# One of the four states of dt*x*B formed on GpSimd instead of VectorE in the first two quarters of a Mamba and mixture-of-experts layer

## The chip, the cores and the metric

The kernel runs on the 8 cores of one Trainium2 chip, one sequence of the batch on each core; the cores exchange nothing. The metric is the device time in microseconds of the slowest core. A core has five engines that run their own instruction streams and meet through semaphores: TensorE (PE in the profile), VectorE (DVE), ScalarE (ACT), GpSimd (POOL) and the queue engine SyncE (SP). DMAs are issued by SP and by GpSimd and move data between the main memory and the on-chip memory (SBUF). Matmul results lie in PSUM.

## The reference

For each sequence of 2048 tokens and 1024 channels, the layer adds the normalised output of a selective state-space block and then that of a mixture of experts:

```
xz = layernorm(x) @ in_proj_w;  x_, z = split(xz)
x_ = silu(causal_conv4(x_) + conv_b)
bcd = x_ @ x_proj_w                       # B (16), C (16) and one column for dt
dt = softplus(bcd[..., -1:] * dt_w + dt_b)
dA  = exp(dt[..., None] * A)              # (token, 2048 channels, 16 states)
dBx = (dt * x_)[..., None] * Bm[:, :, None, :]
h = dA_t * h + dBx_t;  y_t = sum over states of h * C_t      # over all tokens
y = (y + x_ * D) * silu(z) @ out_proj_w
x = x + layernorm(y)
x = x + layernorm(shared_expert(x3) + top-3 of 15 experts(x3))   # x3 = layernorm(x)
```

The change concerns dBx: for each channel and state it is the product of dt*x (one row per channel) and B (one row per state, the same for all channels).

## The kernel before, in words

The tokens go in four quarters of T = 512, the 2048 channels in 16 groups of 128 partitions, the 16 states in four bunches of 4. One *step* is one group and one bunch of one quarter: 4 x 16 x 4 = 256 steps (LAST), numbered in this order, so that `step // 4` is the group counted through (`s_`) and `step % 4` the bunch (`j`). In a step:

- ScalarE (`dtexp`, line 1420) forms dt once per group (L1431, L1432) and the four decays exp(dt*A) of the bunch into `av` (L1440, four instructions of 128x512).
- VectorE (`dbx`, line 1122) forms dt*x once per group into `wdt` (L1128, 128x512) and then dt*x*B of the four states in one instruction into `bv` (L1133, 128x2048). `brep` holds B of the quarter on all partitions.
- VectorE (`scans`, line 1136) runs the recurrence over the four states in one scan from `av` and `bv` into `hv` (L1143, 128x2056; two pad columns in front of each state carry the state of the quarter before).
- VectorE (`outer`, line 1148) copies the last column away (L1152) and multiplies `hv` by C, into the same half of `bv` that held dt*x*B (L1154, 128x2048).
- TensorE (`ysum`, line 1626) sums the four products into one PSUM bank with four matmuls (L1636). At the first bunch of a group it starts the bank with the D term (L1633), for which SP loads a small diagonal `dd` (L658). After the fourth, VectorE multiplies the bank by silu(z) (`yfin`, L1161).

`av` and `bv` have two halves, used by even and odd steps. VectorE's own order in step s is: scan of s, dt*x*B of s+1, copy and product with C of s, and every fourth step the `yfin` of the group before. So dt*x*B of step s+1 may overwrite its half of `bv` when TensorE has summed step s-1 (the semaphore `p_y`), and the scan of s+1 waits for that product (`v_dbx`), for the decays (`a_a`) and for the product with C of s (`v_hc`).

All other work (projections, convolution, the state-space output, norms, router, experts) is put between the steps by a plan: `make_plan` gives each piece a step number on TensorE, ScalarE, VectorE and GpSimd. An engine works its pieces in order of step, and waits of the pieces keep the data right. GpSimd (`pool_prog`, line 887) does no arithmetic in the kernel before; it issues DMAs in order of step: the last two in_proj weights of the first quarter (`load_first`, L892, one at step 0 and one at step 11, each when TensorE has done with the buffer), the conversion of w_out to bf16 in main memory (L966, at step 4, after the product with C of step 3), that of the expert weights, shared expert first (L972, every fourth step from step 9, each after the product with C of the step before), expert weights into SBUF (`load_e`), the indirect DMAs of the router's lists (`scatter`, L912, three each at steps 94, 96, 98 and 100, then later), of the tokens (`gather`, L902) and of the experts' results (`store_y`, L939; L944 for the shared expert). SP has its own list by steps, with the reload of B at the end of each quarter (`load_b`, line 670), which waits until the last products that read the old B are done.

Of the kernel before, what the change touches and what calls it, by code (L numbers as in the profile page):

```python
# [21 lines left out]
T = 512  # L22
# [8 lines left out]
NRT = 2 * NE  # L31
SHARED = NE * CAP
LAST = 256


KC = {}
# [102 lines left out]
def early(i):  # L139

    return UNITS[i].at[("w1", 0)] < LAST

# [188 lines left out]
def build_program():  # L331
# [38 lines left out]
    with st:  # L370
# [3 lines left out]
        def sem(name):  # L374
            return st.enter_context(nc.semaphore(name))
# [12 lines left out]
        def part(name):  # L388
# [17 lines left out]
        brep, crep = bcrep[:, 0], bcrep[:, 1]  # L406
# [4 lines left out]
        av, bv = abv[:, 0:2], abv[:, 2:4]  # L411
# [5 lines left out]
        wdt = ds[:, 3 * T:4 * T].bitcast(F16).rearrange("p (a n) -> p a n", a=2)  # L417
# [81 lines left out]
        d_br, d_cr = sems("d_br", 4), sems("d_cr", 4)  # L499
# [12 lines left out]
        v_x2, v_out, v_chain = sem("v_x2"), sem("v_out"), sem("v_chain")  # L512
        v_wdt, v_dbx, v_scan, v_hcp, v_hc, v_yf = (sem("v_wdt"), sem("v_dbx"), sem("v_scan"),
                                                   sem("v_hcp"), sem("v_hc"), sem("v_yf"))
        v_some = sem("v_some")
        v_rmx, v_msk, v_cw, v_slot = sem("v_rmx"), sem("v_msk"), sem("v_cw"), sem("v_slot")
        a_chain, a_fev, a_tev, a_cev = sem("a_chain"), sem("a_fev"), sem("a_tev"), sem("a_cev")
        a_n1, a_n2, a_n3, a_n4 = sem("a_n1"), sem("a_n2"), sem("a_n3"), sem("a_n4")
# [14 lines left out]
        def xs(q, g):  # L533
            return (16 * q + g) % XR
# [80 lines left out]
        def sp_prog(sy):  # L615
# [54 lines left out]
            def load_b(q, j):  # L670
                if q >= 1:
                    sy.wait_ge(v_dbx, 64 * (q - 1) + 60 + j + 1)
                elif j == 0:
                    sy.wait_ge(d_wxs, 64)
                sy.dma_start(brep[:, 4 * j:4 * j + 4, :],
                             scr_bc[q:q + 1, 4 * j:4 * j + 4, :].partition_broadcast(128)).then_inc(d_br[j], 16)
# [129 lines left out]
            for step in range(0, plan.end):  # L806
                s_, j_ = step // 4, step % 4
# [79 lines left out]
        def pool_prog(g):  # L887
            def load_first(n):
                if n >= 2:
                    g.wait_ge(p_f, od.f[od.unit_end[od.units[n - 2]]] + 1)  # L890
                    g.wait_ge(d_ws[n % 2], 16 * ((n - 2) // 2 + 1))
                g.dma_start(wr[:, n % 2, :], w_in[od.units[n][2]]).then_inc(d_wf[n % 2], 16)  # L892

            def gather(i, a):
                x = UNITS[i]
                k = routed_before(i)
                if k >= 0:
                    g.wait_ge(p_t, od.t[("mT", k, a)] + 1)
                g.wait_ge(v_x2, u_read(i))
                for slot in range(2):  # L900
                    g.wait_ge(d_x3s[slot], X3_VAL[last_of(od.xl, slot, 2 * x.half + 1)])
                g.indirect_dma_start(xg(a), None, scr_x3[x.half],  # L902
                                     bass.IndirectOffsetOnAxis(sinfo[:, x.half, 2 * x.expert + a, 0:1], 0)
                                     ).then_inc(d_xg[a], 16)

            def scatter(q, tb):
                h, b = q // 2, 4 * (q % 2) + tb
                if q == 0:
                    g.wait_ge(d_zi, 32)
                g.wait_ge(v_slot, q + 1)  # L910
                for k in range(3):
                    g.indirect_dma_start(scr_si[h], bass.IndirectOffsetOnAxis(sli[:, h, k, b:b + 1], 0),  # L912
                                         info[:, k, b, :], None).then_inc(d_sc, 16)
                if b == 7:
                    g.wait_ge(d_sc, 24 * 16 * (h + 1))
                    g.dma_start(sinfo[:, h], scr_si[h][0:NRT * 128, :].rearrange("(t p) c -> p t c", p=128)
                                ).then_inc(d_si, 16)
                    g.wait_ge(d_si, 16 * (h + 1))

            def load_e(i, m, piece):  # L920

                x, k = UNITS[i], before(i)
                if k >= 0:
                    if m == 0:
                        g.wait_ge(p_w1, 4 * k + 2 + 2 * piece)
                    else:
                        g.wait_ge(p_c, 4 * k + 2 + 2 * piece)
                if x.routed:
                    g.wait_ge(d_ce[1], 16 * 30)
                else:  # L930
                    g.wait_ge(d_ce[0], 32)
                g.dma_start(wbuf(x.buf, m, piece), scr_e[x.expert, m, piece]).then_inc(e_done(i, m, piece), 16)

            def store_y(i, rw):

                x = UNITS[i]
                g.wait_ge(a_cev, 4 * i + 2 + rw + 1)
                if x.routed:
                    g.indirect_dma_start(scr_y[x.half], bass.IndirectOffsetOnAxis(sinfo[:, x.half, 2 * x.expert + rw, 2:3], 0),  # L939
                                         ysc[:, rw, :], None, bounds_check=bound, oob_is_err=False  # L940
                                         ).then_inc(d_ys[rw], 16)
                else:
                    row = 256 * x.part + 128 * rw
                    g.dma_start(scr_y[x.half].rearrange("(t k) n -> t k n", k=4)[row:row + 128, 3, :],  # L944
                                ysc[:, rw, :]).then_inc(d_ys[rw], 16)

            bound = g.to_reg(4 * (L // 2) - 1)
            for mg in range(4):
                if mg == 1:

                    for n in range(2):
                        g.wait_ge(d_xt[n], 16)
                        g.wait_ge(d_wo3[n], 16)
                g.dma_start(w_first[:, mg, :], w_in[mg]).then_inc(d_wx[mg], 16)
            for n in range(2):
                g.dma_start(wr[:, n, :], w_in[od.units[n][2]]).then_inc(d_wf[n], 16)
            n_cast, n_first = 0, 2
            for step in range(0, plan.end):
                if n_first < 4 and step == od.step[od.unit_end[od.units[n_first - 2]]] + 1:
                    load_first(n_first)  # L960
                    n_first += 1
                if step == 4:
                    g.wait_ge(v_hc, step)
                    for hf in range(2):
                        for u in range(2):
                            g.dma_start(scr_out[hf, u], w_out[hf, u]).then_inc(d_wo, 16)  # L966

                if step % 4 == 1 and 8 < step and step not in (61, 65, 77, 81) and n_cast < 32:
                    e, wi = (15 + n_cast // 2) % 16, n_cast % 2
                    src = (s_w1, s_w2)[wi] if e == 15 else (e_w1, e_w2)[wi][e]  # L970
                    g.wait_ge(v_hc, step)
                    g.dma_start(scr_e[e, wi], src).then_inc(d_ce[n_cast >= 2], 16)  # L972
                    n_cast += 1
                for task in plan.pool.get(step, []):
                    if task[0] == "gather":
                        gather(task[1], task[2])
                    elif task[0] == "load":
                        load_e(*task[1:])
                    elif task[0] == "y":
                        store_y(*task[1:])  # L980
                    elif task[0] == "scatter":
                        scatter(task[1], task[2])


        def dve_prog(v):
# [136 lines left out]
            def dbx(step):  # L1122
                s_, j = step // 4, step % 4
                q, g = s_ // 16, s_ % 16
                if j == 0:
                    v.wait_ge(a_dt, s_ + 1)
                    v.wait_ge(a_sx, 4 * q + g // 4 + 1)
                    v.tensor_mul(wdt[:, s_ % 2, :], dtv[:, s_ % 2, :], xr[:, xs(q, g), :]).then_inc(v_wdt, 1)  # L1128
                    v.wait_ge(v_wdt, s_ + 1)
                v.wait_ge(d_br[j], 16 * (q + 1))  # L1130
                if step >= 2:
                    v.wait_ge(p_y, step - 1)
                v.tensor_mul(bv[:, step % 2, :, 2:T + 2], wdt[:, s_ % 2, :].unsqueeze(1).broadcast_to((128, 4, T)),  # L1133
                             brep[:, 4 * j:4 * j + 4, :]).then_inc(v_dbx, 1)

            def scans(step):

                v.wait_ge(v_dbx, step + 1)
                v.wait_ge(a_a, step + 1)
                if step >= 1:  # L1140
                    v.wait_ge(v_hcp, step)
                    v.wait_ge(v_hc, step)
                v.tensor_tensor_scan(hv[:].rearrange("p n t -> p (n t)"),  # L1143
                                     av[:, step % 2].rearrange("p n t -> p (n t)"),
                                     bv[:, step % 2].rearrange("p n t -> p (n t)"), 0.0,
                                     AL.mult, AL.add).then_inc(v_scan, 1)
# [864 lines left out]
```

## Time and profile before

| | us |
|---|---|
| time before, median of 3 runs | 2529.72 (2508.02 to 2581.08) |
| span of the profiled execution, core 4, slowest of 8 | 2525.0 |
| the listed time next above that span | 2529.72 |
| spans of all cores | 2493.9 to 2525.0 |
| VectorE busy | 1914.8 (76%) |
| ScalarE busy | 1568.9 (62%) |
| TensorE matmul busy | 1555.5 (62%) |
| GpSimd busy | 374.4 (15%) |

The times listed are not marked with the execution that was profiled; the span is the time between that execution's first and last instruction. The profile times are microseconds from the span's start unless marked ns. The steps run from 114.6 (scan of step 0) to 2082 (product with C of step 255); step 128, where the third quarter starts, begins at 1079.0. What stands ahead is the start (norm, projection and convolution of the first quarter), behind 2082 the tail (experts of the second half, combination, output). In a row of the windows, the five busy times are in the order TensorE matmul, TensorE weight load, VectorE, ScalarE, GpSimd, each with the count of instructions in brackets. In a row of lines, "128x2056 f16" is partitions x elements per partition. In a row of the timeline, a bracket at the end gives the engine's idle time just before and what ended it. Busy time of GpSimd is rough.

### The profile page before, as it was taken

To read this page: it belongs to the slowest core of one execution; us is meant where nothing else is said; L and a number is where in the kernel's file an instruction comes from. 1 tells how busy PE (TensorE), PEld (TensorE's weight loads), DVE (VectorE), ACT (ScalarE), POOL (GpSimd) and SP (SyncE) were. 2 spreads that over 40 slices of the span, in tenths; PEclk is the share of its full clock that TensorE was granted. 3 is DMA by queue.
4 is the path that set the end of the run, shared out by engine and by line. 5 is a ranking of instruction groups with operands and counts; after the bars stand their busy time and mean duration, and the time that the engine had idled before them with its cause. 6 is when DMAs were issued, how large, how long until landed. Compare 5 with 4: busy or idle time off the path is not lost.

```text
span 2525.0 us, 29195 instructions; the slowest of 8 cores (2493.9 to 2525.0 us)
## 1 busy us (share of the span) xinstructions
PE 1555.5 (62%) x7736; PEld 757.0 (30%) x7736; DVE 1914.8 (76%) x1558; ACT 1568.9 (62%) x2879; POOL 374.4 (15%) x302
## 2 busy tenths in 40 slices
PE   3624345455474655445646577657878767679995
PEld 1201111111132211112322243224444433246662
DVE  1286999999999999999799999989898993310003
ACT  5634865655688576647786687586677754244443
POOL 0000000000000500000005011001764420212220
PEclk9857577767787777667867788778999988889998
DMA  9497444443644556585723144243466637789975
GB/s 201 129 154 113 107 93 109 112 87 106 191 133 109 82 122 132 98 179 110 176 65 94 40 158 171 83 143 93 162 229 237 218 125 260 230 277 314 309 241 214
DMA packets 83119, 391.91 MB, mean 155 GB/s; under 512 B 21356, under 2 KB 30188, under 8 KB 55176
## 3 DMA queue, kind: packets, MB, share of 16 engines
q0 software_dynamic: 26272, 183.69, 31.5%
q1 hardware_dynamic: 56680, 206.28, 25.3%
q8 instruction: 70, 1.15, 0.2%
q14 instruction: 97, 0.79, 0.1%
HBM read 420.42 MB, written 123.64 MB: 215 GB/s over the span
## 4 chain that ended last, share of the span: by engine, by line
issue 33%; PE 24%; DVE 15%; DMA 13%; ACT 11%; another core or an unknown queue 2%; DVEq 1%; POOL 1%; SPq 0%; ACTq 0%; POOLq 0%
PE ps_y L1636 6%; DVE abv L1154 5%; PE ps_a L1665 5%; PE ps_c L1682 4%; DMA scr_y<-ysc,sinfo 4%; DVE hv L1143 4%; PE ps_f L1546 3%; ACT abv L1440 3%; PE ps_f L1584 2%; DMA bcrep<-scr_bc 1%; DMA wa<-scr_e 1%; DMA scr_x<-xt 1%; DMA wr<-scr_out 1%; PE ps_f L1560 1%
## 5 line engine op out<-in xcount | busy, mean ns | idle before, releaser
L1143 DVE TENSOR_TENSOR_SCAN hv<-abv 128x2056 f16<-128x2056 f16 x256 | 1136.6, 4440 | 49.6 <-ACT abv L1440 31.1
L1440 ACT ACTIVATE abv<-ds,kc 128x512 f16<-128x512 f16 x1024 | 654.4, 711 | 68.5 <-DVE hv L1143 49.8
L1636 PE MATMUL ps_y<-abv,km 128*128 128x512 f16 x1024 | 357.5, 484 | 503.6 <-DVE abv L1154 503.4
L1133 DVE TENSOR_TENSOR abv<-ds,bcrep 128x2048 f16<-128x2048 f16 x256 | 309.3, 1208 | 63.2 <-PE ps_y L1636 47.5
L1154 DVE TENSOR_TENSOR abv<-hv,bcrep 128x2048 f16<-128x2048 f16 x256 | 312.2, 1220 | 3.9 <-DMA bcrep<-scr_bc 3.9
L1636 PEld LDWEIGHTS ps_y<-abv,km 128*128 128x128 f16 x1024 | 102.7, 111 | 691.4 <-issue 647.9
L1546 PE MATMUL ps_f<-xlnT,wr 128*128 128x512 bf16 x896 | 250.9, 434 | 30.1 <-ACT zr L1322 16.0
L1682 PE MATMUL ps_c<-wa,hT 128*128 128x512 bf16 x800 | 197.1, 399 | 33.0 <-ACT hT L1406 16.8
L1028 DVE BATCH_NORM_STATS2 bst<-ps_f 128x6 f32<-128x512 f32 x6 | 4.2, 698 | 268.8 <-PE ps_f L1702 268.8
L1406 ACT ACTIVATE hT<-ps_a,b 128x256 bf16<-128x256 f32 x304 | 126.1, 470 | 126.0 <-PE ps_a L1665 125.2
L1633 PE MATMUL ps_y<-xr,dd 128*128 128x512 f16 x64 | 30.8, 482 | 233.3 <-DVE zr L1161 197.7
L902 POOL DMA_INDIRECT xgu<-scr_x,sinfo x60 | 99.1, 1652 | 463.7 <-PE ps_t L1643 305.1
L1665 PE MATMUL ps_a<-xgu,wa 128*128 128x256 bf16 x1216 | 146.6, 281 | 15.7 <-ACT xgu L1397 7.8
L972 POOL DMA_DIRECT2D scr_e<-e_w x30 | 15.2, 507 | 946.4 <-DVE abv L1154 946.4
L1546 PEld LDWEIGHTS ps_f<-xlnT,wr 128*128 128x128 bf16 x896 | 98.6, 111 | 175.8 <-issue 103.3
L1418 ACT ACTIVATE ysc<-ps_c,sinfo 128x512 bf16<-128x512 f32 x120 | 81.4, 686 | 108.2 <-PE ps_c L1682 61.1
L1665 PEld LDWEIGHTS ps_a<-xgu,wa 128*128 128x128 bf16 x1216 | 121.5, 101 | 42.0 <-issue 18.4
L1584 PE MATMUL ps_f<-wr,zr 128*128 128x512 bf16 x448 | 120.1, 429 | 8.7 <-DMA wr<-scr_out 7.3
L1682 PEld LDWEIGHTS ps_c<-wa,hT 128*128 128x128 bf16 x800 | 79.3, 102 | 135.0 <-issue 59.3
L1309 ACT ACTIVATE xr<-ps_f,kc 128x512 f16<-128x512 f32 x64 | 43.9, 686 | 119.7 <-PE ps_f L1560 119.7
L939 POOL DMA_INDIRECT scr_y<-ysc,sinfo x60 | 96.7, 1612 | 141.2 <-ACT ysc L1418 129.1
L912 POOL DMA_INDIRECT scr_si<-info,sli x48 | 104.7, 2182 | 41.4 <-DVE info L1096 27.7
(230 smaller groups left out, 1931.8 us busy)
## 6 DMA issues: line engine op xcount, KB each, us to landing
wa<-scr_e POOLq DMA_DIRECT2D x68, 1024.0 KB
scr_e<-e_w POOLq DMA_DIRECT2D x30, 2048.0 KB, 13.9
wr<-scr_in SPq DMA_DIRECT2D x24, 1024.0 KB, 8.3
bcrep<-scr_e SPq DMA_DIRECT2D x20, 1024.0 KB
bcrep<-scr_bc SPq DMA_DIRECT2D x32, 512.0 KB, 7.9
xt<-x SPq DMA_DIRECT2D x30, 512.0 KB, 5.0
wr<-scr_out SPq DMA_DIRECT2D x14, 1024.0 KB, 8.6
wa<-scr_e SPq DMA_DIRECT2D x12, 1024.0 KB
```

The source lines that it names most:

```text
L902: g.indirect_dma_start(xg(a), None, scr_x3[x.half], bass.IndirectOffsetOnAxis(sinfo[:, x.half, 2 * x.expert + a, 0:1], 0)).then_inc(d_xg[a ...
L912: g.indirect_dma_start(scr_si[h], bass.IndirectOffsetOnAxis(sli[:, h, k, b:b + 1], 0), info[:, k, b, :], None).then_inc(d_sc, 16)
L1133: v.tensor_mul(bv[:, step % 2, :, 2:T + 2], wdt[:, s_ % 2, :].unsqueeze(1).broadcast_to((128, 4, T)), brep[:, 4 * j:4 * j + 4, :]).then_in ...
L1143: v.tensor_tensor_scan(hv[:].rearrange("p n t -> p (n t)"), av[:, step % 2].rearrange("p n t -> p (n t)"), bv[:, step % 2].rearrange("p n ...
L1154: v.tensor_mul(bv[:, step % 2, :, 2:T + 2], hv[:, :, 2:T + 2], crep[:, 4 * j:4 * j + 4, :]).then_inc(v_hc, 1)
L1406: inst = s.activation(hT[:, hb, :], AB[c % 2][:, (hb % 2) * 256:(hb % 2 + 1) * 256], ACT.Relu, bias=b1[:, UNITS[i].expert, hb:hb + 1])
L1440: inst = s.activation(av[:, step % 2, n, 2:T + 2], dtv[:, s_ % 2, :], ACT.Exp, scale=k_a[:, g, 4 * j + n:4 * j + n + 1])
L1546: inst = t.matmul(ps[:], w[:, m, k, :], xlnT[:, k, :], start=(k == 0), stop=(k == 7))
L1584: inst = t.matmul(ps[:], zr[:, xs(q, g), tb * 128:(tb + 1) * 128], w[g // 8][:, g % 8, :], start=(g == 0), stop=(g == NG - 1))
L1636: inst = t.matmul(YB[:], k_eyh, bv[:, step % 2, n, 2:T + 2], start=False, stop=(j == 3 and n == 3))
L1665: inst = t.matmul(AB[c % 2][:, (hb % 2) * 256:(hb % 2 + 1) * 256], w[:, k, (hb % 4) * 128:(hb % 4 + 1) * 128], rows[:, k, :], start=(k == ...
L1682: inst = t.matmul(CB[rw][:], hT[:, k, rw * 128:(rw + 1) * 128], w[:, k, :], start=(k == 0), stop=(k == 7))
```

## The change

In steps 1 to 127 (the first two quarters; `GDBX = 128`) VectorE forms dt*x*B of three states (128x1536) and GpSimd that of the fourth (128x512), into the same half of `bv`. GpSimd's product of step s is issued two steps ahead in its list: those of steps 1 and 2 at its step 0, that of step s+2 at its step s, ahead of the DMAs that GpSimd issues in that step. It waits for dt*x of the group (`v_wdt`), for B (`d_br`), and for TensorE's sum of step s-2 (`p_y`). A new semaphore `g_dbx` counts these products. The scan of a step waits for it as well, so does the dt*x product that overwrites a half of `wdt`, and so does SP's reload of B. Step 0 and steps 128 to 255 are as before.

```diff
@@ -31,6 +31,7 @@
 NRT = 2 * NE
 SHARED = NE * CAP
 LAST = 256
+GDBX = 128
 
 
 KC = {}
@@ -512,7 +513,7 @@
         v_x2, v_out, v_chain = sem("v_x2"), sem("v_out"), sem("v_chain")
         v_wdt, v_dbx, v_scan, v_hcp, v_hc, v_yf = (sem("v_wdt"), sem("v_dbx"), sem("v_scan"),
                                                    sem("v_hcp"), sem("v_hc"), sem("v_yf"))
-        v_some = sem("v_some")
+        v_some, g_dbx = sem("v_some"), sem("g_dbx")
         v_rmx, v_msk, v_cw, v_slot = sem("v_rmx"), sem("v_msk"), sem("v_cw"), sem("v_slot")
         a_chain, a_fev, a_tev, a_cev = sem("a_chain"), sem("a_fev"), sem("a_tev"), sem("a_cev")
         a_n1, a_n2, a_n3, a_n4 = sem("a_n1"), sem("a_n2"), sem("a_n3"), sem("a_n4")
@@ -670,6 +671,7 @@
             def load_b(q, j):
                 if q >= 1:
                     sy.wait_ge(v_dbx, 64 * (q - 1) + 60 + j + 1)
+                    sy.wait_ge(g_dbx, min(GDBX - 1, 64 * (q - 1) + 60 + j))
                 elif j == 0:
                     sy.wait_ge(d_wxs, 64)
                 sy.dma_start(brep[:, 4 * j:4 * j + 4, :],
@@ -944,6 +946,17 @@
                     g.dma_start(scr_y[x.half].rearrange("(t k) n -> t k n", k=4)[row:row + 128, 3, :],
                                 ysc[:, rw, :]).then_inc(d_ys[rw], 16)
 
+            def dbx(step):
+                s_, j = step // 4, step % 4
+                q = s_ // 16
+                g.wait_ge(v_wdt, s_ + 1)
+                g.wait_ge(d_br[j], 16 * (q + 1))
+                if step >= 2:
+                    g.wait_ge(p_y, step - 1)
+                if step == 1:
+                    g.wait_ge(v_dbx, 1)
+                g.tensor_mul(bv[:, step % 2, 3, 2:T + 2], wdt[:, s_ % 2, :], brep[:, 4 * j + 3, :]).then_inc(g_dbx, 1)
+
             bound = g.to_reg(4 * (L // 2) - 1)
             for mg in range(4):
                 if mg == 1:
@@ -956,6 +969,9 @@
                 g.dma_start(wr[:, n, :], w_in[od.units[n][2]]).then_inc(d_wf[n], 16)
             n_cast, n_first = 0, 2
             for step in range(0, plan.end):
+                for ahead in range(1 if step == 0 else step + 2, step + 3):
+                    if ahead < GDBX:
+                        dbx(ahead)
                 if n_first < 4 and step == od.step[od.unit_end[od.units[n_first - 2]]] + 1:
                     load_first(n_first)
                     n_first += 1
@@ -1125,17 +1141,22 @@
                 if j == 0:
                     v.wait_ge(a_dt, s_ + 1)
                     v.wait_ge(a_sx, 4 * q + g // 4 + 1)
+                    if 2 <= s_ < GDBX // 4 + 2:
+                        v.wait_ge(g_dbx, min(GDBX - 1, 4 * s_ - 5))
                     v.tensor_mul(wdt[:, s_ % 2, :], dtv[:, s_ % 2, :], xr[:, xs(q, g), :]).then_inc(v_wdt, 1)
                     v.wait_ge(v_wdt, s_ + 1)
                 v.wait_ge(d_br[j], 16 * (q + 1))
                 if step >= 2:
                     v.wait_ge(p_y, step - 1)
-                v.tensor_mul(bv[:, step % 2, :, 2:T + 2], wdt[:, s_ % 2, :].unsqueeze(1).broadcast_to((128, 4, T)),
-                             brep[:, 4 * j:4 * j + 4, :]).then_inc(v_dbx, 1)
+                n = 3 if 1 <= step < GDBX else 4
+                v.tensor_mul(bv[:, step % 2, 0:n, 2:T + 2], wdt[:, s_ % 2, :].unsqueeze(1).broadcast_to((128, n, T)),
+                             brep[:, 4 * j:4 * j + n, :]).then_inc(v_dbx, 1)
 
             def scans(step):
 
                 v.wait_ge(v_dbx, step + 1)
+                if 1 <= step < GDBX:
+                    v.wait_ge(g_dbx, step)
                 v.wait_ge(a_a, step + 1)
                 if step >= 1:
                     v.wait_ge(v_hcp, step)
```

## Rows read from the trace of the kernel before

**Rows 1.** Windows: stretch, length, busy us by engine, TensorE clock, DMA share.
```profile
250.00:1072.00 822.00, 424.49 (x1513) 163.41 (x1513) 794.60 (x553) 554.87 (x980) 50.37 (x44) 0.72 0.50 114
1072.00:2082.00 1010.00, 670.66 (x3520) 342.48 (x3518) 925.53 (x677) 709.43 (x1338) 241.14 (x163) 0.83 0.48 143
```

**Rows 2.** Lines of VectorE, whole span: busy us, mean ns, idle before.
```profile
L1143 DVE TENSOR_TENSOR_SCAN hv<-abv 128x2056 f16<-128x2056 f16 x256 | 1136.6, 4440 | 49.6 <-ACT abv L1440 31.1 <-DVE abv L1154 0.7 <-issue 0.2
...
L1133 DVE TENSOR_TENSOR abv<-ds,bcrep 128x2048 f16<-128x2048 f16 x256 | 309.3, 1208 | 63.2 <-PE ps_y L1636 47.5 <-DVE ds L1128 15.6 <-DMA bcrep<-scr_bc 0.2
...
L1128 DVE TENSOR_TENSOR ds<-ds,xr 128x512 f16<-128x512 f16 x64 | 26.1, 407 | 49.8 <-ACT ds L1432 49.7
```

**Rows 3.** Timeline of VectorE from step 93: start us, duration us, line, operation.
```profile
826.38 4.44 DVE L1143 TENSOR_TENSOR_SCAN hv<-abv 128x2056 f16<-128x2056 f16 x1
830.74 1.20 DVE L1133 TENSOR_TENSOR abv<-ds,bcrep 128x2048 f16<-128x2048 f16 x1
...
831.93 1.22 DVE L1154 TENSOR_TENSOR abv<-hv,bcrep 128x2048 f16<-128x2048 f16 x1
833.25 4.44 DVE L1143 TENSOR_TENSOR_SCAN hv<-abv 128x2056 f16<-128x2056 f16 x1
837.60 1.20 DVE L1133 TENSOR_TENSOR abv<-ds,bcrep 128x2048 f16<-128x2048 f16 x1
...
840.12 4.44 DVE L1143 TENSOR_TENSOR_SCAN hv<-abv 128x2056 f16<-128x2056 f16 x1
...
845.12 1.23 DVE L1133 TENSOR_TENSOR abv<-ds,bcrep 128x2048 f16<-128x2048 f16 x1 [0.24 <-DVE ds L1128]
```

**Rows 4.** Timeline of GpSimd in the same stretch.
```profile
827.24 4.44 POOL L912 DMA_INDIRECT scr_si<-info,sli  x1 [3.96 <-DVE info L1096]
831.98 2.05 POOL L912 DMA_INDIRECT scr_si<-info,sli  x1 [0.30 <-issue]
834.33 4.12 POOL L912 DMA_INDIRECT scr_si<-info,sli  x1 [0.30 <-issue]
838.76 0.96 POOL L912 DMA_INDIRECT scr_si<-info,sli  x1 [0.30 <-issue]
...
841.29 4.04 POOL L912 DMA_INDIRECT scr_si<-info,sli  x1 [0.30 <-issue]
```

**Rows 5.** Lines of GpSimd: first row 0 to 1100, others 2090 to 2525.
```profile
L912 POOL DMA_INDIRECT scr_si<-info,sli x12 | 33.8, 2815 | 7.3 <-DVE info L1096 4.0 <-issue 3.3
...
L939 POOL DMA_INDIRECT scr_y<-ysc,sinfo x30 | 30.3, 1011 | 58.3 <-ACT ysc L1418 51.4 <-issue 6.8
...
L916 POOL DMA_DIRECT2D sinfo<-scr_si x1 | 1.7, 1687 | 2.9 <-DMA scr_si<-info,sli 2.9
```

**Rows 6.** Waits of VectorE, 250 to 1072: us in total, times, longest.
```profile
DVE hv L1143 <- ACT abv L1440: 6.6, 5, 2.1
```

**Rows 7.** Waits of all engines, 100 to 225: us in total, times, longest.
```profile
PE ps_y L1633 <- DMA dd<-scr_dg: 35.5, 1, 35.5
...
DVE abv L1133 <- PE ps_y L1636: 28.1, 1, 28.1
```

**Rows 8.** Timeline of GpSimd, SP and TensorE, 100 to 225.
```profile
143.13 2.00 POOL L966 DMA_DIRECT2D scr_out<-w_out  x4 [9.76 <-DVE abv L1154]
...
144.26 8.82 SPq L658 DMA_DIRECT2D dd<-scr_dg  x2
...
178.53 0.51 POOL L972 DMA_DIRECT2D scr_e<-s_w  x1 [33.40 <-DVE abv L1154]
...
220.53 0.54 POOL L892 DMA_DIRECT2D wr<-w_in  x1 [41.49 <-PE ps_f L1546]
...
221.35 3.61 PE L1546 MATMUL ps_f<-xlnT,wr 128*128 128x512 bf16 x16
```

**Rows 9.** DMA issues, 100 to 230: KB each, median us to landing.
```profile
wr<-w_in POOLq DMA_DIRECT2D x2, 1024.0 KB, 9.0
scr_e<-s_w POOLq DMA_DIRECT2D x1, 2048.0 KB, 29.8
```

## The prediction, made before the changed kernel was run

> **What bounds the kernel now.** I read four views in this order. First the windows: in the 822 us from 250 to 1072 VectorE is busy 795, ScalarE 555, TensorE 424 and GpSimd 50, and in the next 1010 us VectorE is still the fullest with 926 [rows 1]. So VectorE sets the pace of the 256 steps, and what the change adds to its chain in the first 128 is not caught up in the second half. Then the lines: a step is one scan of 4.44 us, one product dt\*x\*B (L1133) of 1.208, the small copy and the product with C (L1154), with a 128x512 product of 0.407 more in every fourth step [rows 2]. Then the order of time: the scans at 833.25 and 840.12 stand 6.87 apart, and the product with C ends at 833.15, 0.10 before the scan that waits for it [rows 3]. There is no hole in which a new wait could hide. Last, GpSimd, since the change gives it arithmetic.
>
> **How GpSimd lives beside VectorE.** It does no arithmetic before; what it has that reads SBUF is the indirect DMAs. In the tail, where VectorE is mostly idle, one takes 1.01 us; in the first 1100 us one takes 2.82 [rows 5]. Five of them show why. The one that starts at 827.24 ends at 831.68, and the scan beside it ended at 830.82. The next starts at 831.98 beside the product with C that ends at 833.15, and ends at 834.03. Those of 834.33 and 841.29 end at 838.45 and 845.33, after scans that ended at 837.69 and 844.56 [rows 3, 4]. Each of the four ends 0.76 to 0.88 after a VectorE instruction has ended, whatever it had waited; the one of 838.76, which starts as a product ends (838.80), takes 0.96. So GpSimd waits for VectorE's two-input instruction, gets in at its end, and does its work there. (Spans on GpSimd are rough, but the pattern repeats.) VectorE shows no delay, as the read there is short. The new product reads two operands during its whole length.
>
> **The rule against the change.** The Trainium skill, "SBUF — State Buffer", section "Who interferes with whom", says that a VectorE instruction with two SBUF inputs and a GpSimd instruction that reads SBUF exclude each other, and that the one that comes second is fully blocked until the first has finished. The trace agrees for GpSimd's side, with the four ends of 0.76 to 0.88 above; that VectorE is blocked for the whole of a GpSimd instruction no run here shows yet. By the rule the sum is the forecast's; by VectorE's undelayed rows alone it would be the hidden rival's below.
>
> **The change, part by part.**
>
> 1. *VectorE's product shrinks* from 2048 to 1536 columns in 127 steps (step 0 keeps four states). 1.208 for 2048 and 0.407 for 512 [rows 2] give 0.521 ns a column, so 512 columns are 0.267 us: 127 x 0.267 = -33.9 us.
>
> 2. *GpSimd's product of 512 columns.* It waits for TensorE to have summed step-2, as VectorE's does, so it is ready to run soon after the scan of step-1 has begun and then waits for that scan. At the scan's end it is there first and VectorE's own product waits behind it; in a step with j = 0 it needs dt\*x first and comes in one boundary later. In either place its length is added to VectorE's chain. No row shows a product on GpSimd. From below: the same product on VectorE, 0.41 [rows 2]. From above: GpSimd's longest instruction in the idle tail, 1.69 [rows 5]. I take the middle, 1.05, which is near GpSimd's 0.96 and 1.01 where nothing holds it. The Trainium skill, "GPSIMD Engine Reference", section 3.1, has 4497 ns for 2048 fp32 columns on GpSimd; a quarter is an estimate of 1.12, and the sum would be 9 us higher.
>
> 3. *Handing back.* VectorE leaves 0.10 behind its own semaphore [rows 3]; GpSimd 0.30 between two of its instructions (831.68 to 831.98 [rows 4]). Bounds 0 to 0.30, I take 0.15. A step then gains 1.05 + 0.15 - 0.267 = 0.933, and 127 steps 118.5 us.
>
> 4. *New waits.* The scan waits for GpSimd, and everything of VectorE is queued behind it; by point 2 the product is then done, so the price is in point 2 already. Where it isn't, the late-grant rival below has it. The wait ahead of dt\*x is for a product that an earlier scan has waited for: nothing; without that cover it would be one product, 1.05, in every fourth step. SP's reload of B waits for both engines; GpSimd's product is at most 1.2 us behind VectorE's and the next use is four steps (28 us) away: nothing; without that cover 1.2 us eight times. VectorE waits for ScalarE 6.6 us between 250 and 1072 [rows 6]; longer steps swallow 0 to 6.6, I take -3.
>
> 5. *GpSimd's queue.* No DMA is added, but each that it issues in steps 0 to 125 now stands behind a product. Twelve indirect DMAs (steps 94 to 100) of 2.82 + 0.30 make 9.4 us for three, against a longer step of some 8.0: 0 to 5 us in all, which I leave at 0, as the next product has most of a step to spare. At the start it matters more. VectorE stands 28.1 us behind TensorE, which waits 35.5 for the small load dd [rows 7]. SP issues that load at 144.26; GpSimd issues the w_out casts at 143.13 and a shared-expert cast at 178.53 [rows 8], and 178.53 + 29.8 [rows 9] is 208.3, when TensorE goes on. These two casts are let go as the scans of steps 4 and 9 begin, so a step is 35.4 / 5 = 7.1 there, and the scan of step 5 begins at 150. With the change the w_out casts follow the product of step 6, behind that scan: 150 + 4.4 + 1.05 + 5 x 0.93 = 160. By then dd has landed, and the 28.1 go. In their place: the shared-expert cast follows the product of step 11 (scan of step 10 at 178.5 + 7.1 = 185.6 without the stall, + 4.4 + 1.05 + 9.3 = 200), and lands at 230. The last first-quarter weights (L892, 220.53 before) are issued at 216 now, but behind that cast in the same queue: 230 + 9.0 [rows 9] = 239. TensorE needs them ahead of its sum of step 13 (3.6 for two projections [rows 8], 1.0 for the sum): 243.6. VectorE wants that sum at the end of the scan of step 14, 214.0 + 4.4 + 14 x 0.93 = 231.4: a new stall of 12. Between 0 and 28 it could be anything; I take 12, so -28 + 12 = -16.
>
> **The sum.** 118.5 - 16 - 3 = +99.5 us. It is made against the profiled execution: a span of 2525.0, and of the times shown the one just above it, 2529.7, which is also their median. Forecast 2629.
>
> **The rivals.**
>
> *Hidden, so not slower.* GpSimd gets its operands beside the 4.44 us scan, is done in 1.05 and nobody waits. For it: no VectorE row is lengthened beside an indirect DMA. Against it: the four delayed ends [rows 3, 4] and 2.82 against 1.01 [rows 5]. The place is the scan of every step; it decides as soon as GpSimd adds under 0.267 us to a step. The early casts then move less and the new stall comes out at 15, so -33.9 - 28 + 15 = -47: 2483.
>
> *Late grant.* VectorE's instructions follow each other so closely that GpSimd gets in only when VectorE stands at the scan's new wait. Then both hand-overs lie open: 0.30 + 1.05 + 0.24 (what VectorE leaves behind dt\*x [rows 3]) - 0.267 = 1.32 a step, 168 in all; with -16 and -3 it is +149: 2679. For it: the product's record begins 0.08 before the scan's ends (830.74 and 830.82 [rows 3]), without a gap. Against it: the waiting DMAs did get in right behind a scan.
>
> *A cheap product.* At 0.41 with 0.15 a step gains 0.293: 37 - 19 = +18: 2548. At the dear end, 1.69 with 0.30, it gains 1.72: +200, 2730.
>
> **How the numbers follow.** Forecast 0.57, late grant 0.20, hidden 0.13, cheap 0.10. About 2% (50 us, below 2479 or above 2580) is what a measurement of this kernel can tell from no change. Forecast and late grant lie above 2580: slower 0.77. The hidden case lies at 2483, and a third of it, with a smaller new stall, below 2479: faster 0.04. The rest, 0.19, is within 2%. The range goes from the cheap case, 2545, to 2700, beyond the late grant; 0.13 is left out below and some 0.05 above.
>
> **What would show it.** Right: 127 GpSimd products whose records, waiting included, end about 1 us after a scan's end; VectorE's L1133 in the 1536-column form either lengthened or with idle time of about 1 us ahead of it; scans some 7.8 apart in plain steps up to step 127 and 6.87 after; no wait on dd near step 8, and a shorter one on wr near step 13. Late grant: VectorE idle ahead of the scan, waiting for GpSimd. Hidden: GpSimd products of about 1 us inside the scans, and scans 6.6 apart. Wrong in the size: plain steps longer by less than 0.6 or by more than 1.3 us.

## The result and the profile after

The changed kernel takes 2597.22 us, median of 4 runs (2595.48 to 2614.75), against 2528.87 for the kernel before in the same comparison: a ratio of 1.030, 95% interval 1.024 to 1.037. The ratio leaves out runs well above the fastest of their kernel, such as the 2581.08 of the kernel before, and so is not the quotient of the two medians. The forecast was 2629, slower, in a range of 2545 to 2700. The profiled execution has a span of 2593.9 on its slowest core, 2, against 2525.0 before on core 4: +68.9. Averaged over the eight cores the span goes from 2505.8 to 2575.5, +69.7.

The windows of the changed kernel answer to [rows 1] (stretch, length, busy time of TensorE matmul, weight load, VectorE, ScalarE, GpSimd, clock, DMA). The first ends where step 128 begins, one step later than that of [rows 1], and the second with the last step:

```profile
250.00:1142.00 892.00, 428.13 (x1487) 165.18 (x1511) 860.19 (x552) 550.32 (x973) 373.49 (x155) 0.72 0.54 107
1142.00:2152.00 1010.00, 669.15 (x3471) 343.11 (x3518) 918.35 (x672) 705.33 (x1330) 243.86 (x163) 0.83 0.47 141
```

In the first stretch GpSimd goes from 50 to 373 us and VectorE, which gave a quarter of each product away, from 795 to 860, some 6 of it for the one step more. The second is nearly what it was. VectorE by lines, each form by itself, answers to [rows 2]:

```profile
L1164 DVE TENSOR_TENSOR_SCAN hv<-abv 128x2056 f16<-128x2056 f16 x256 | 1137.9, 4445 | 53.8 <-ACT abv L1461 32.9 <-POOL abv L958 2.3 <-issue 0.5
...
L1152 DVE TENSOR_TENSOR abv<-ds,bcrep 128x1536 f16<-128x1536 f16 x127 | 197.2, 1553 | 17.5 <-PE ps_y L1657 9.7 <-DVE ds L1146 7.8
L1152 DVE TENSOR_TENSOR abv<-ds,bcrep 128x2048 f16<-128x2048 f16 x129 | 155.9, 1209 | 35.8 <-PE ps_y L1657 15.9 <-DMA bcrep<-scr_bc 12.2 <-DVE ds L1146 7.7
L1173 DVE COPY h_last<-hv 128x4 f16<-128x4 f16 x256 | 75.2, 294 | 0.1
```

The shorter product takes longer on average, 1553 ns against 1209 for the full one. The delay does not stand in a column of waits: the scan waits 2.3 us for GpSimd in all. It stands inside VectorE's records. The timelines of VectorE and GpSimd in steps of the second quarter, answering to [rows 3, 4], show where:

```profile
635.71 4.44 DVE L1164 TENSOR_TENSOR_SCAN hv<-abv 128x2056 f16<-128x2056 f16 x1
640.07 1.84 DVE L1152 TENSOR_TENSOR abv<-ds,bcrep 128x1536 f16<-128x1536 f16 x1
641.84 0.15 DVE L1173 COPY h_last<-hv 128x4 f16<-128x4 f16 x1
641.91 1.21 DVE L1175 TENSOR_TENSOR abv<-hv,bcrep 128x2048 f16<-128x2048 f16 x1
643.22 4.44 DVE L1164 TENSOR_TENSOR_SCAN hv<-abv 128x2056 f16<-128x2056 f16 x1
647.58 0.40 DVE L1146 TENSOR_TENSOR ds<-ds,xr 128x512 f16<-128x512 f16 x1
648.22 0.96 DVE L1152 TENSOR_TENSOR abv<-ds,bcrep 128x1536 f16<-128x1536 f16 x1 [0.24 <-DVE ds L1146]
649.10 1.12 DVE L1173 COPY h_last<-hv 128x4 f16<-128x4 f16 x1
650.14 1.21 DVE L1175 TENSOR_TENSOR abv<-hv,bcrep 128x2048 f16<-128x2048 f16 x1
```

```profile
637.19 3.91 POOL L958 TENSOR_TENSOR abv<-ds,bcrep 128x512 f16<-128x512 f16 x1 [3.60 <-PE ps_y L1657]
648.25 1.95 POOL L958 TENSOR_TENSOR abv<-ds,bcrep 128x512 f16<-128x512 f16 x1 [7.15 <-DVE ds L1146]
```

GpSimd's first product starts at 637.19, in the middle of a scan that ends at 640.15, and ends at 641.10, 0.95 behind it. VectorE's product, queued at 640.07, takes 1.84 in place of the 0.93 to 0.96 that it takes alone: 0.91 more. In the step with dt\*x GpSimd starts at 648.25, 0.03 after VectorE's product has begun; that one takes its 0.96, and the next instruction, the small copy, takes 1.12 in place of 0.16. Of the 127 steps 121 show one or the other, 86 a lengthened product and 35 a lengthened copy; the six others lie between steps 90 and 101. The scans of a plain step stand 7.51 apart in place of 6.87.

How long GpSimd's instruction is by itself stands in the line's own view (durations min, median, max in ns):

```profile
L958 POOL TENSOR_TENSOR abv<-ds,bcrep x127: 1149/2606/4172, 117.3 to 1128.1; 128x512 f16<-128x512 f16 x127
```

1.149 us where nothing held it, and up to 4.17 with the wait for a scan inside the record.

The distances of all 255 scans from the next, after less before (core 2 and core 4), add up so: by kind of step the medians are 0.63 to 0.69, which makes 83 us in 127 steps; the stall at step 9 is 27.5 shorter and one at step 14 is 7.7 longer; the rest of the first half cancels to +0.6: +63.8. The second half is +6.8, of which 12.1 lies at step 130. The start is 0.9 shorter and the tail 0.8. 63.8 + 6.8 - 1.7 = 68.9.

The two early places, and the late one, by waits and by the timeline. First the waits of 100 to 260 (us in total, times, longest), against [rows 7]:

```profile
PE ps_f L1567 <- DMA wr<-w_in: 8.9, 1, 8.9
DVE abv L1152 <- PE ps_y L1657: 6.9, 1, 6.9
```

and GpSimd's DMAs there, against [rows 8]:

```profile
157.68 2.05 POOL L982 DMA_DIRECT2D scr_out<-w_out  x4
...
196.35 0.56 POOL L988 DMA_DIRECT2D scr_e<-s_w  x1
...
212.09 0.59 POOL L894 DMA_DIRECT2D wr<-w_in  x1
```

The casts are issued 14.6 and 17.8 later than before, since each stands behind a product. The wait on dd is gone, and TensorE stands 8.9 on the last first-quarter weights instead. In the third quarter VectorE waits for the new B:

```profile
1172.49 1.23 DVE L1152 TENSOR_TENSOR abv<-ds,bcrep 128x2048 f16<-128x2048 f16 x1 [11.95 <-DMA bcrep<-scr_bc]
```

### The profile page after: what moved, and what is told of

It is laid out like the page before. It is cut to its first block, busy times and chain, and to the rows that moved or that the text cites. A ratio compares the mean times of both kernels' runs of the same rounds, so it can differ in the third digit from the quotient of the medians.

```text
span 2593.9 us, 29772 instructions; the slowest of 8 cores (2561.1 to 2593.9 us)
## 1 busy us (share of the span) xinstructions
PE 1559.5 (60%) x7634; PEld 761.1 (29%) x7736; DVE 1994.9 (77%) x1558; ACT 1569.6 (61%) x2879; POOL 747.0 (29%) x429
## 4 chain that ended last, share of the span: by engine, by line
issue 37%; PE 23%; DVE 17%; DMA 11%; ACT 9%; POOL 1%; DVEq 1%; another core or an unknown queue 0%; ACTq 0%; SPq 0%; POOLq 0%
DVE abv L1175 6%; PE ps_y L1657 6%; DVE hv L1164 5%; PE ps_a L1686 5%; PE ps_c L1703 5%; PE ps_f L1567 3%; ACT abv L1461 2%; DMA scr_y<-ysc,sinfo 2%; PE ps_f L1605 2%; DMA bcrep<-scr_bc 2%; DMA wa<-scr_e 1%; DMA scr_x<-xt 1%; DVE h_last L1173 1%; DMA wr<-scr_in 1%; DMA xt<-x 1%
## 5 line engine op out<-in xcount | busy, mean ns | idle before, releaser
L1657 PE MATMUL ps_y<-abv,km 128*128 128x512 f16 x1024 | 364.1, 492 | 556.6 <-DVE abv L1175 556.4
L958 POOL TENSOR_TENSOR abv<-ds,bcrep 128x512 f16<-128x512 f16 x127 | 366.5, 2886 | 678.3 <-PE ps_y L1657 370.4
L1152 DVE TENSOR_TENSOR abv<-ds,bcrep 128x2048 f16<-128x2048 f16 (+1 forms) x256 | 353.2, 1380 | 53.3 <-PE ps_y L1657 25.6
L1703 PE MATMUL ps_c<-wa,hT 128*128 128x512 bf16 x770 | 191.3, 399 | 35.9 <-ACT hT L1427 17.1
```

Source lines behind the costliest of these rows:

```text
L958: g.tensor_mul(bv[:, step % 2, 3, 2:T + 2], wdt[:, s_ % 2, :], brep[:, 4 * j + 3, :]).then_inc(g_dbx, 1)
L1152: v.tensor_mul(bv[:, step % 2, 0:n, 2:T + 2], wdt[:, s_ % 2, :].unsqueeze(1).broadcast_to((128, n, T)), brep[:, 4 * j:4 * j + n, :]).then_ ...
L1657: inst = t.matmul(YB[:], k_eyh, bv[:, step % 2, n, 2:T + 2], start=False, stop=(j == 3 and n == 3))
L1703: inst = t.matmul(CB[rw][:], hT[:, k, rw * 128:(rw + 1) * 128], w[:, k, :], start=(k == 0), stop=(k == 7))
```

## The experiments

The theory is that while GpSimd reads SBUF, VectorE's instructions are held, and the reverse. Each of the first five kernels tells this from another cause of the 0.91.

**Only write.** GpSimd writes the same columns and reads nothing:

```diff
-  g.tensor_mul(bv[:, step % 2, 3, 2:T + 2], wdt[:, s_ % 2, :], brep[:, 4 * j + 3, :]).then_inc(g_dbx, 1)
+  g.memset(bv[:, step % 2, 3, 2:T + 2], 0.0).then_inc(g_dbx, 1)
```

> GpSimd's product is replaced by a memset of the same 128x512 columns: it writes them and reads nothing, at the same place with the same waits; the fourth state of steps 1 to 127 gets zeros. Theory (GpSimd's reading shuts out VectorE's second operand): nothing holds VectorE, its 128x1536 product takes 0.96 and plain steps are 6.60 apart in place of 7.51; the time is 127 x 0.91 = 116 us under the changed kernel's, near 2480. Rival (any GpSimd instruction that touches SBUF, or its write to the same buffer, holds VectorE): plain steps stay at 7.3 to 7.5, the time near 2580 to 2600.

Plain steps are 6.60 apart. VectorE's timeline and GpSimd's instruction beside it:

```profile
650.41 0.96 DVE L1152 TENSOR_TENSOR abv<-ds,bcrep 128x1536 f16<-128x1536 f16 x1 [0.24 <-DVE ds L1146]
651.28 0.16 DVE L1173 COPY h_last<-hv 128x4 f16<-128x4 f16 x1
...
657.16 0.93 DVE L1152 TENSOR_TENSOR abv<-ds,bcrep 128x1536 f16<-128x1536 f16 x1
```

```profile
650.41 0.52 POOL L958 MEMSET abv<- 128x512 f16 x1 [7.96 <-DVE ds L1146]
654.70 0.52 POOL L958 MEMSET abv<- 128x512 f16 x1 [3.77 <-PE ps_y L1657]
```

The memset of 650.41 runs beside VectorE's product and neither is lengthened; that of 654.70 runs inside a scan in its 0.52. The semaphores, the place and the shared buffer are the same as in the changed kernel, so none of them is the price. The hold comes with GpSimd's reads. Of this kernel's two times, 2500.7 and 2538.6, the lower is still 20 over the 2480 expected, so the time gains less than the steps: see the timed run below.

**Read one operand.**

```diff
-  g.tensor_mul(bv[:, step % 2, 3, 2:T + 2], wdt[:, s_ % 2, :], brep[:, 4 * j + 3, :]).then_inc(g_dbx, 1)
+  g.tensor_copy(bv[:, step % 2, 3, 2:T + 2], brep[:, 4 * j + 3, :]).then_inc(g_dbx, 1)
```

> GpSimd's product is replaced by a copy of B's 128x512 columns: one operand read in place of two, so the fourth state of steps 1 to 127 gets B instead of dt*x*B. Theory (held for as long as GpSimd reads): a hold between a third and two thirds of 0.91, an estimate of 0.45, so plain steps about 7.05 apart (6.9 to 7.2). Rival (a fixed price for each GpSimd instruction that reads): 7.5.

**Half the columns.**

```diff
+  m = T // 2 if step >= 2 else T
-  g.tensor_mul(bv[:, step % 2, 3, 2:T + 2], wdt[:, s_ % 2, :], brep[:, 4 * j + 3, :]).then_inc(g_dbx, 1)
+  g.tensor_mul(bv[:, step % 2, 3, 2:m + 2], wdt[:, s_ % 2, 0:m], brep[:, 4 * j + 3, 0:m]).then_inc(g_dbx, 1)
```

> GpSimd's product has 256 columns in place of 512 from step 2 on; the other 256 columns of the fourth state are left out (they keep what the half of the buffer held). Theory: the hold goes with the columns, 0.45 to 0.55, so plain steps 7.05 to 7.15 apart. Rival (a fixed price of an instruction): 7.4 to 7.5.

Plain steps are 6.95 to 6.97 apart with the copy and 7.01 to 7.03 with the half product. VectorE's product, held, with the copy:

```profile
652.54 1.30 DVE L1152 TENSOR_TENSOR abv<-ds,bcrep 128x1536 f16<-128x1536 f16 x1
```

and with the half product:

```profile
642.59 1.36 DVE L1153 TENSOR_TENSOR abv<-ds,bcrep 128x1536 f16<-128x1536 f16 x1
```

The holds are 0.37 and 0.43, against 0.91; the second is just under the 0.45 to 0.55 expected. The times, 2541.3 in the one run of the first and 2552.4 and 2578.9 in the two of the second, lie between the write-only and the changed kernel, as the steps do. GpSimd's own lengths, first the copy, then the half product:

```profile
L958 POOL COPY abv<-bcrep x127: 613/2807/4699, 117.8 to 1079.1; 128x512 f16<-128x512 f16 x127
```

```profile
L959 POOL TENSOR_TENSOR abv<-ds,bcrep x127: 666/2465/4696, 118.6 to 1082.0; 128x256 f16<-128x256 f16 x126, 128x512 f16<-128x512 f16 x1
```

Shortest length less hold is 1.149 - 0.91 = 0.24, 0.613 - 0.37 = 0.24 and 0.666 - 0.43 = 0.24. So 0.24 of an instruction holds nobody in plain steps, and the rest is the hold. Where the 0.24 lies, GpSimd's ends tell: in plain steps they come 0.94, 0.41 and 0.46 behind the scan's end, so 0.20 of each instruction has run under the scan, and VectorE goes on 0.03 before GpSimd's record ends. Behind VectorE's product the copy is held for 0.96, 0.42 and 0.48, the length less 0.19. It is no fixed price. Half the columns take 0.483 off, 1.9 ns a column of two operands, where VectorE's own product costs 0.52 ns a column. An estimate by these rates: with 256 columns on GpSimd and the others on VectorE, a plain step would still be 0.43 - 256 x 0.00052 = 0.30 longer than before. Smaller shares were not run.

**The product into a spare buffer, VectorE at full width.**

```diff
+  gsc = sb("gsc", (128, T), F16)
...
+  if step >= 2:
+      g.wait_ge(g_dbx, step - 1)
-  g.tensor_mul(bv[:, step % 2, 3, 2:T + 2], wdt[:, s_ % 2, :], brep[:, 4 * j + 3, :]).then_inc(g_dbx, 1)
+  g.tensor_mul(gsc[:], wdt[:, s_ % 2, :], brep[:, 4 * j + 3, :]).then_inc(g_dbx, 1)
...
-  n = 3 if 1 <= step < GDBX else 4
+  n = 4
```

> VectorE forms all four states again, and GpSimd forms the same product as in the changed kernel into a buffer that nobody reads. Theory: the hold is GpSimd's alone and does not depend on whose buffer it writes or on VectorE's shorter form, so VectorE's 128x2048 product takes 1.20 + 0.91 = 2.1 where GpSimd comes in first and plain steps are 7.78 apart, the time near 2595 + 127 x 0.267 = 2629. Rival (the stretch comes from two engines writing one buffer, or from the 128x1536 form): 6.87 and the time near or under that of the kernel before.

```profile
645.01 2.10 DVE L1155 TENSOR_TENSOR abv<-ds,bcrep 128x2048 f16<-128x2048 f16 x1
```

That is 1.20 + 0.90, and plain steps are 7.76 to 7.78 apart. GpSimd's product costs the same wherever it writes. The time, one run, was 2651.65, 23 over the number expected. That excess is not in the first half, which is 85 longer than before: the second half is 15 longer, and the part behind the last scan 25, at a granted clock of 0.82 (2180 to 2650) against 0.90 before (2090 to 2525). What lowered the clock there, one run cannot tell.

**GpSimd comes late.** The product waits for the end of the scan too:

```diff
                 if step == 1:
                     g.wait_ge(v_dbx, 1)
+                g.wait_ge(v_scan, step)
```

> The changed kernel, with one more wait: GpSimd's product starts only when the scan of the step before has ended, so it comes too late to be ahead of VectorE's product. Theory (it gets in at the next boundary and holds VectorE there): VectorE's product takes 0.96, the copy behind it about 1.1 in all four kinds of step, and plain steps stay at 7.5. Rival (behind VectorE's product it gets in only when VectorE stands idle at the scan's wait, the late grant): plain steps 7.7 to 8.0 with VectorE idle ahead of the scan. Second rival (a copy with one input isn't held, so it covers part): 7.3.

```profile
642.34 0.93 DVE L1153 TENSOR_TENSOR abv<-ds,bcrep 128x1536 f16<-128x1536 f16 x1
642.57 1.71 POOL L959 TENSOR_TENSOR abv<-ds,bcrep 128x512 f16<-128x512 f16 x1 [5.84 <-DVE hv L1165]
643.19 1.12 DVE L1174 COPY h_last<-hv 128x4 f16<-128x4 f16 x1
644.22 1.21 DVE L1176 TENSOR_TENSOR abv<-hv,bcrep 128x2048 f16<-128x2048 f16 x1
645.54 4.44 DVE L1165 TENSOR_TENSOR_SCAN hv<-abv 128x2056 f16<-128x2056 f16 x1
```

Now every step is like the dt\*x step of the changed kernel: VectorE's product takes its 0.93, the copy takes 1.12, and plain steps are 7.54 to 7.56 apart; 2597.3 in one run. The late-grant rival falls: up to step 127 VectorE's scans wait for GpSimd three times, 6.4 us in all. The second rival falls too, since the copy, with one input of four columns a partition, is held as well. Why a copy with one input is held, no run shows.

**What an offload without a hold is worth.** The write-only kernel, timed:

> The kernel with GpSimd's memset in place of its product again, timed: what the offload would be worth if nothing held VectorE (the fourth state of steps 1 to 127 gets zeros). Theory: 127 x 0.267 = 34 us on VectorE's chain, less what the queue of GpSimd gives back at the reload of B, so 10 to 34 us, ratio 0.986 to 0.996. Rival: the whole 34 plus the stall of step 9, 50 to 60 us, ratio 0.976 to 0.980.

The ratio is 0.998, interval 0.993 to 1.002: no clear difference. The interval leaves room for a gain of 17 us at most, the low end of what was expected, and the rival falls. On the profiled core, 2, against core 4 before, the shorter products should bring 34 us and the stall at step 9 is 28 shorter, but the first half gains only 27 in all and the second loses 4. The rest is given back on the way:

```profile
DVE abv L1152 <- PE ps_y L1657: 21.5, 7, 11.7
DVE hv L1164 <- ACT abv L1461: 13.9, 7, 5.3
DVE abv L1152 <- DMA bcrep<-scr_bc: 12.2, 1, 12.2
DVE abv L1175 <- DMA bcrep<-scr_bc: 10.1, 1, 10.1
```

These are VectorE's waits from 130 to 1200. In the first half it waits 19.7 for TensorE, 11.7 of it at the new stall of step 14, and 13.3 for ScalarE's decays, where the kernel before waits 6.6 for them [rows 6]. The reload of B costs 22; it lies at the start of the second half, which loses only 4 because waits of the kernel before at steps 131, 144 and 145, 18 in all, are gone.

**The wait for B.** In the changed kernel GpSimd's casts of steps 125 and 129 and SP's last load of B lie so:

```profile
1132.25 0.53 POOL L988 DMA_DIRECT2D scr_e<-e_w  x1
1149.24 0.50 POOL L988 DMA_DIRECT2D scr_e<-e_w  x1 [16.47 <-DVE abv L1175]
```

```profile
1133.24 0.32 SPq L677 DMA_DIRECT2D bcrep<-scr_bc  x1
```

GpSimd's product of step 127 ends at 1132.29, VectorE's at 1133.11: this load waited for VectorE, as before, and not for GpSimd. It landed 39.1 later. The next run is the changed kernel without the cast at step 125:

```diff
-  if step % 4 == 1 and 8 < step and step not in (61, 65, 77, 81) and n_cast < 32:
+  if step % 4 == 1 and 8 < step and step not in (61, 65, 77, 81, 125) and n_cast < 32:
```

> The changed kernel, with the cast that GpSimd issues at step 125 left for the next slot, so that all later casts move by four steps. Theory (the 12 us that VectorE waits for the new B at step 131 come from that cast, which now follows the product of step 127 and runs beside the reload of B): the 12.0 us wait goes to under 2, the rest of the first 128 steps stays at 63 to 65 us over the kernel before. Rival (the reload is late because SP now waits for GpSimd's product too): the wait stays at 10 to 14 us.

No row of VectorE waiting for B is left between 1000 and 1250, so the 12 us came with that cast, and not with SP's new wait. In the kernel before the two casts are issued at 1057.74 and 1086.28, 28.5 apart and the first 12.5 ahead of that load; here they are 17.0 apart and the first 1.0 ahead of it. Which of the two makes the load late is not shown, as the run takes both away. The first half of the profiled core, 5, is +57.4 against core 4 before, under the 63 to 65 expected; averaged over the cores it is 1022.6, as in the changed kernel (1020.9). The time was 2577.9, one run.

**The stall at step 9.** Four kernels change only the queue of the kernel before. The first spreads the w_out casts; the second also leaves out the cast at 125; the third also loads dd two steps earlier:

```diff
-  if step == 4:
-      g.wait_ge(v_hc, step)
-      for hf in range(2):
-          for u in range(2):
-              g.dma_start(scr_out[hf, u], w_out[hf, u]).then_inc(d_wo, 16)
+  if step in (7, 11, 15, 19):
+      g.wait_ge(v_hc, step)
+      hf, u = divmod((step - 7) // 4, 2)
+      g.dma_start(scr_out[hf, u], w_out[hf, u]).then_inc(d_wo, 16)
...
-  if j_ == 0:
-      while n_dd < min(64, s_ + 2):
+  if j_ == 2:
+      while n_dd < min(64, s_ + 3):
```

> The kernel before, with all products on VectorE; only the four w_out casts are moved, from step 4 together to steps 7, 11, 15 and 19, one each. Theory (the small load dd stood behind the casts): TensorE's wait on dd and the 28.1 us of VectorE go, the scan of step 10 comes near 185.5 instead of 213.6, and the time falls by 20 to 28 us, 0.8 to 1.1%, ratio 0.989 to 0.992. Rival (the stall has another cause, or comes back at a later load): the same time, ratio 0.997 to 1.003.

> The kernel before with both edits of the queue: w_out casts at steps 7, 11, 15, 19 and no cast at step 125. Theory: as with the spread casts alone, and the 3.9 us wait for B or C at step 131 goes too, ratio 0.987 to 0.991, if the casts that end four steps later hold nothing up behind step 150; rival: they do, and it is no better than the spread casts alone.

> The kernel before with the spread casts, no cast at step 125, and SP's load of dd moved two steps ahead (step 4s+2 in place of 4s+4), so that the one of step 16 is issued before SP stands at step 11 behind the last first-quarter weights. Theory (each stall at the start is one small load that stands behind casts): the 29 us at step 17 go and none of that size follows, the scan of step 76 comes 25 to 30 us earlier than in the kernel before, ratio 0.985 to 0.992. Rival (the casts only push the stall to the next load): again a stall of 20 us or more before step 76, ratio 0.997 to 1.005.

The ratios are 1.004 (1.000 to 1.009), 1.001 (0.998 to 1.005) and 1.012 (1.005 to 1.018): no gain, and the third is a loss, under 2% but clear of noise. Step 9 is 28.2 shorter in all three (against core 4 before), and the stall comes back: at step 17 behind dd in the first and second,

```profile
PE ps_y L1632 <- DMA dd<-scr_dg: 37.0, 1, 37.0
```

and, when dd is early, at step 19 behind a load of x:

```profile
ACT xl L1211 <- DMA xt<-x: 38.1, 1, 38.1
```

(The rows are of the first and third.) The theory that it is one small load falls for these. And the stall has spread: in the profiled execution of the kernel before, step 9 is 28 longer on cores 1, 2 and 4 alone, and cores 3, 5, 6 and 7 have 7 to 11 at step 19; in these runs all eight cores have it, 24 to 30 at step 17 or 36 to 40 at step 19. The 3.9 us wait at step 131 goes in the second run, as expected. What the three have in common is up to 3 MB written by casts in four steps. So the last one keeps the casts to 2 MB in four steps:

```diff
-  if step == 4:
-      g.wait_ge(v_hc, step)
-      for hf in range(2):
-          for u in range(2):
-              g.dma_start(scr_out[hf, u], w_out[hf, u]).then_inc(d_wo, 16)
+  if step in (9, 17):
+      g.wait_ge(v_hc, step)
+      for u in range(2):
+          g.dma_start(scr_out[step // 16, u], w_out[step // 16, u]).then_inc(d_wo, 16)
-  if step % 4 == 1 and 8 < step and step not in (61, 65, 77, 81) and n_cast < 32:
+  elif step % 4 == 1 and 4 < step and step not in (61, 65, 77, 81) and n_cast < 32:
```

> The kernel before, with GpSimd's early casts in another order and never more than 2 MB written in one slot of four steps: first shared-expert cast at step 5, half of w_out at step 9, second shared-expert cast at 13, the other half of w_out at 17, the other experts from 21 on (one slot later than before). Theory (a load starves where two casts lie in the rings together): the 28.1 us at step 9 go, no wait of over 10 us comes up to step 76, the scan of step 76 comes 20 to 28 us earlier, ratio 0.986 to 0.993. Rival (at the start any order of these casts holds some load up): a stall of 20 us or more before step 76 again, ratio 0.997 to 1.01.

The ratio is 0.996, interval 0.993 to 0.999, median 2510.4: slightly under the kernel before, and less than expected. The stall is gone on all cores (on the profiled one, 6, VectorE waits 5.2 for TensorE, once, up to 700) and the scan of step 76 comes 17 us earlier there than on core 4 before. That it buys 0.4% and not 1% fits the cores: only three of the eight had the 28 us to give. The order of the casts changed with their amount, so that the amount alone does it is not shown.

## Why the prediction was right, point by point

*What bounds the kernel* held. VectorE sets the pace and the delay passes on to the end.

*VectorE's shorter product*, -0.267: measured 0.93 to 0.96 against 1.20, and plain steps of 6.60 in place of 6.87 where GpSimd only writes. Right.

*GpSimd's product and the handing back*, 1.05 + 0.15 = 1.20: this is the term that was mis-sized. The length was guessed well (1.149 at its shortest), but the sum put the whole of it on VectorE and added a hand-back. Measured is a hold of 0.91: 0.20 of GpSimd's instruction lies under the scan, and handing back costs nothing, as VectorE goes on 0.03 before GpSimd's record ends. The rows had hinted at the first: the four indirect DMAs ended 0.76 to 0.88 after VectorE's end while a free one took 0.96 [rows 4]. A step gains 0.65 and not 0.933, so 127 steps 83 and not 118.5. That is 35 us, and the forecast is high by 32 in the time and 31 in the span. The other terms came near by errors that cancel: -19 in the sum, -14 measured, of which -20 is the early queue, +12 the reload of B and -6 the rest. The estimate of 1.12 from the Trainium skill's "GPSIMD Engine Reference", section 3.1, agrees with the 1.149; as the sum took it, it would have put the forecast higher still.

*The exclusion by reads* held in both directions, and the Trainium skill's "SBUF — State Buffer", section "Who interferes with whom", with it: two readers exclude each other (0.91), a GpSimd instruction that only writes does not contend (6.60). Blocked for the whole instruction is a little too much, by 0.19 to 0.24. The prediction's reason why the indirect DMAs did not lengthen VectorE's rows, a short read, was not tested.

*The place*: GpSimd is first at the scan's end in plain steps and one boundary later in those with dt\*x, as forecast; the late run, with plain steps of 7.54 to 7.56 against 7.51, shows that the place changes the price by 0.05 at most.

*New waits at nothing*: the scan waits 2.3 us for GpSimd in all, so right. SP's reload of B was costed at nothing with four steps (28 us) of slack, but its last load took 39.1 and VectorE waited 12.0. The wait of SP is not the cause, as the run without the cast at 125 shows. The step that failed is that among GpSimd's moved DMAs only the early ones were priced: the cast of step 125 now follows the product of step 127 and is issued 1.0 ahead of that load. The swallowed waits on ScalarE, -3, were 0 (6.1 after against 6.6).

*The early queue*, -28 + 12: measured -27.5 + 7.7, at step 14 and behind the weights, as forecast; the issue times 160, 200 and 216 came out as 157.7, 196.4 and 212.1. But it was a term of three cores. Cores 1, 2 and 4 have that stall in the profiled execution before, and core 4, against which the sum was made, is one of them: their first half grew by 58 to 65. On cores 0, 3, 5 and 6 it grew by 73 to 75, without that credit.

*The rivals*: the hidden case fell with the hold in 121 of 127 steps, the late grant with the 2.3 us that the scan waits for GpSimd and with the late run, the cheap product with 1.149.

## What to carry to other kernels

Do not hand a GpSimd instruction that reads SBUF to a stretch in which VectorE works on two-input instructions without a gap: here VectorE saves 0.52 ns a column and loses 1.9. Look for the proof in the trace first: GpSimd records that grow until just behind the end of a VectorE record hint at the exclusion before anything is changed. When an engine's list gets a new wait, follow every DMA behind it to the end of the list and on all cores, and not only where the kernel stalls today.

## What had not been expected

The hold stands inside the record of VectorE's next instruction, whatever that is: a copy of 128x4 went from 0.16 to 1.12, and the views of waits show next to nothing (2.3 us of some 110). And the early stall moved from load to load (dd at step 9, dd at step 17, x at step 19, 28 to 39 us each on the profiled cores) and from three cores to all eight, instead of going away, until the casts were reordered and thinned out.
